# Relative products of an attention kernel: eight queries in three products of 128 rows, value products in two groups

**Profile.** One profiled execution on the slowest core, in us unless ns is written; L12 is line 12 of the kernel. 1 busy time (PEld: TensorE's weight loads), 2 busy tenths in 40 slices (PEclk: granted clock), 3 DMA queues, 4 the chain that ended last, 5 costly groups with the idle time before them and its releaser, 6 DMA issues. The chain is left out here.

```text
span 1148.8 us, 34185 instructions
## 1 busy us (share of the span) xinstructions
PE 1038.7 (90%) x14962; PEld 670.5 (58%) x14962; DVE 689.2 (60%) x1282; ACT 485.7 (42%) x788; POOL 338.8 (29%) x233
## 2 busy tenths in 40 slices
PE   4757978899999989999999989999999989999978
PEld 2216643666556755766557755666557755676645
DVE  5891649464876388554876388654875388503622
ACT  2105720574227622574227622574227622574312
POOL 4410600061323333161323333161322323002424
PEclk9999985899999999999999999999999999999989
DMA  5950431044511454044511354043511354002232
GB/s 118 270 163 22 150 95 54 13 149 117 154 47 35 146 148 121 21 149 110 155 52 37 131 158 126 21 150 107 149 56 43 132 152 131 12 3 86 74 96 71
DMA packets 89187, 115.51 MB, mean 101 GB/s; under 512 B 22320, under 2 KB 67504, under 8 KB 84528
## 3 DMA queue, kind: packets, MB, share of 16 engines
q1 hardware_dynamic: 89040, 113.33, 33.6%
HBM read 78.04 MB, written 35.26 MB: 99 GB/s over the span
## 5 line engine op out<-in xcount | busy, mean ns | idle before, releaser
L627 ACT ACTIVATE probs<-ps 128x512 f32<-128x512 f32 x512 | 294.4, 597 | 166.7 <-PE ps L1180 134.2
L859 DVE TENSOR_REDUCE col_max<-ps 128x2 bf16<-128x1024 f32 x256 | 302.9, 1227 | 60.5 <-PE ps L1152 59.2
L529 POOL TENSOR_TENSOR probs<-probs,spread 128x512 f32<-128x512 f32 x128 | 164.1, 1282 | 460.3 <-DVE probs L876 442.4
L1180 PE MATMUL ps<-qrel,rel 128*128 128x32 bf16 x5120 | 210.2, 194 | 0.0
L645 ACT ACTIVATE probs<-ps 128x512 f32<-128x512 f32 x136 | 81.4, 599 | 299.0 <-PE ps L1243 298.8
L1180 PEld LDWEIGHTS ps<-qrel,rel 128*128 128x128 bf16 x5120 | 180.7, 101 | 0.0
L1196 PE MATMUL ps<-probs,v_ones 128*32 128x256 f32 x2048 | 158.7, 390 | 0.9
L1173 PE MATMUL ps<-qst,kst 128*128 128x64 bf16 x2560 | 130.3, 195 | 10.2 <-DMA qst<-max_rows_by_slot 5.0
L1264 PE MATMUL ps<-probs,wd 128*128 128x512 f32 x272 | 139.3, 600 | 0.0
L1173 PEld LDWEIGHTS ps<-qst,kst 128*128 128x128 bf16 x2560 | 99.3, 99 | 62.4 <-issue 48.1
L1133 PE MATMUL ps<-k_pc,content_op 64*128 64x384 bf16 (+2 forms) x512 | 82.4, 341 | 53.8 <-DVE col_max L859 36.5
(11 more groups left out here) (156 smaller groups left out, 1173.1 us busy)
## 6 DMA issues: line engine op xcount, KB each, us to landing
spread<-combine_rows SPq DMA_DIRECT2D x256, 128.0 KB, 3.1
qrel<-q_rows SPq DMA_DIRECT2D x32, 384.0 KB
qst<-q_rows SPq DMA_DIRECT2D x16, 384.0 KB
kst<-k_rows SPq DMA_DIRECT2D x16, 384.0 KB
kst_far<-k_rows SPq DMA_DIRECT2D x16, 384.0 KB
q_rows<-q_pc SPq DMA_DIRECT2D x8, 384.0 KB, 2.8
k_rows<-k_pc SPq DMA_DIRECT2D x8, 384.0 KB, 2.5
q_rows<-q_even SPq DMA_DIRECT2D x8, 384.0 KB, 3.2
```

Of the source, the lines that this page charges most:

```text
L529: pool.tensor_tensor(inner[:, n % NINNER, :], gated[:, n % NGATED, :], spread[:, n % NSPREAD, :], ALU.mult).then_inc(inner_done, 1)
L627: act.activation(probs[:, u % 2, :, q0:q0 + QG], bank[n % NT].rearrange("p (h q) -> p h q", q=QG), ACT.Exp, scale=SCORE_SCALE).then_inc(ex ...
L859: dve.tensor_reduce(col_max[:, u // (NL // 2), :, u % (NL // 2)], ps[:, pair:pair + 2, :], AX_X, ALU.max).then_inc(group_maxima, 1)
L1180: last = pe.matmul(by_query[:, :, j:j + 2], rel[:, t0:t0 + P], qrel[:, :, q0:q0 + 2], start=False, stop=(j == QG - 2), skip_group_check=True)
```

**Starting point.**

| what | value |
|---|---|
| median of three runs | 1153.23 us |
| profiled execution: its own time, its span | 1150.58 us, 1148.8 us |
| TensorE products / weight loads | 90% / 58% of the span, 14962 each |
| VectorE, ScalarE, GpSimd | 60%, 42%, 29% |
| relative products (L1180) | 5120, 210.2 us busy |
| content products (L1173, near and far tiles) | 4096, 196.4 us busy |
| value products (L1196) | 2048, 158.7 us busy |
| exponentials (L627) | 512, 294.4 us busy, 597 ns each |
| granted TensorE clock | 0.97 of full speed on average |

**Reference program.**

```python
dist = jnp.clip(arange(s)[:, None] - arange(s)[None, :], -128, 128) + 128
rel_pos = rel_emb[dist]                                   # s x s x 8
scores = jnp.einsum('bhqd,bhkd->bhqk', q, k)              # content
scores = scores + jnp.einsum('bhqd,qkd->bhqk', q, rel_pos)  # relative
attn = softmax(scores / sqrt(8))
local_ctx = jnp.einsum('bhqk,bhkd->bhqd', attn, v)        # values
```

**Change tried.** Eight queries (an octet) of all heads now go through three relative products. The 8 classes (query modulo 8) with 48 rows each make 384 rows, laid into three operands of 128 rows; a class that is cut (2 and 5) is accumulated by two products. Each operand has its own table (`rel[m]`), whose groups of rows are the one table shifted by the class; they are loaded at the start. GpSimd orders q's pieces by class, a store per pair of pieces writes them to DRAM, and 20 loads per batch (4 before) read them into `qrel`, which GpSimd fills with zeros at the start. The value products of two quarters go together, after tiles 3 and 7 of each eight. Two buffers now share the place of others (`k_t` that of `x1`, `rest` that of `linear`).

```diff
-        rel = sb("rel", [P, TW], BF16)
+        rel = [sb(f"rel_{m}", [P, TW], BF16) for m in range(len(REL_ROWS))]
-        q_even, q_odd = sb("q_even", [P, 3, S], BF16), sb("q_odd", [P, 3, S], BF16)
+        q_cls = sb("q_cls", [P, 3, CLS, OCT], BF16)
-        qrel = sb("qrel", [P, H, S], BF16)
+        qrel = [sb(f"qrel_{m}", [P, len(rows), H, OCT], BF16) for m, rows in enumerate(REL_ROWS)]
...
+CLS = 8
+OCT = S // CLS
+REL_ROWS = [[(0, 0, 6, 0), (1, 0, 6, 48), (2, 0, 4, 96)],
+            [(2, 4, 2, 0), (3, 0, 6, 16), (4, 0, 6, 64), (5, 0, 2, 112)],
+            [(5, 2, 4, 0), (6, 0, 6, 32), (7, 0, 6, 80)]]
+N_REL = sum(len(rows) for rows in REL_ROWS)
...
-        VALUES = (1, 3, 5, 7)
+        VALUES = {3: (0, 1), 7: (2, 3)}
...
-                store_rows(q_dram[1], q_even[:], False)
-                store_rows(q_dram[2], q_odd[:], False)
+                for r, (pq, _) in enumerate(PIECES):
+                    sp.dma_start(q_cls_dram[:, r].rearrange("c p o -> p c o"), q_cls[:, pq]).then_inc(pieces_stored, 16)
...
+                def issue(to, source):
+                    nonlocal issued
+                    sp.dma_start(to, source).then_inc(stacks_in, 16)
+                    if fed is not None and NSPREAD + issued < BLK:
+                        load_spread(fed, NSPREAD + issued)
+                    issued += 1
...
-                    for t in range(2):
-                        sp.dma_start(qrel[rows, HP * t:HP * (t + 1), :].rearrange("p h q -> p (h q)"),
-                                     rows_of(q_dram[1 + s], t)).then_inc(stacks_in, 16)
-                        spread_next(5 * s + 3 + t)
+                for m, parts in enumerate(REL_ROWS):
+                    for c, r, n, row in parts:
+                        for s in range(2):
+                            issue(qrel[m][row:row + HD * n, c - parts[0][0], HP * s:HP * (s + 1), :].rearrange(
+                                      "p h o -> p (h o)"),
+                                  q_cls_dram[c, r:r + n].rearrange("r (s d a) o -> s r d (a o)", s=2, d=HD)[s])
+            def load_tables():
+                sp.wait_ge(rel_base_done, 1)
+                sp.nop(nofuse=True)
+                for m, parts in enumerate(REL_ROWS):
+                    for c, r, n, row in parts:
+                        sp.dma_start(rel[m][row:row + HD * n, :],
+                                     rel_base[HD * r:HD * (r + n), CLS - 1 - c:CLS - 1 - c + TW]).then_inc(rel_in, 16)
...
             load_stacks(0)
+            load_tables()
             load_maxima(0, 0)
...
-                for parity, dst in enumerate((q_even, q_odd)):
-                    pool.tensor_copy(dst[:, :, parity:S:2], q_pc[:, :, parity:S:2]).then_inc(q_copies_done, 1)
+                by_class = q_pc[:].rearrange("p r (o c) -> p r c o", c=CLS)
+                for half in range(2):
+                    classes = slice(half * CLS // 2, (half + 1) * CLS // 2)
+                    pool.tensor_copy(q_cls[:, :, classes], by_class[:, :, classes]).then_inc(q_copies_done, 1)
...
-                for j in range(0, QG if near(kb, g) else 0, 2):
-                    q0 = QG * g + j
-                    t0 = P * kb - q0 + S - 1
-                    last = pe.matmul(by_query[:, :, j:j + 2], rel[:, t0:t0 + P], qrel[:, :, q0:q0 + 2],
-                                     start=False, stop=(j == QG - 2), skip_group_check=True)
+                for o in range(QG // CLS if near(kb, g) else 0):
+                    octet = QG * g // CLS + o
+                    t0 = P * kb - CLS * octet + S - 1
+                    for m, parts in enumerate(REL_ROWS):
+                        first = CLS * o + parts[0][0]
+                        last = pe.matmul(by_query[:, :, first:first + len(parts)], rel[m][:, t0:t0 + P],
+                                         qrel[m][:, :, :, octet].rearrange("p c h -> p h c"), start=False,
+                                         stop=(o == QG // CLS - 1 and m == len(REL_ROWS) - 1), skip_group_check=True)
...
-                        values(b, n // UNIT - 1, [VALUES.index(n % UNIT)], fed)
+                        values(b, n // UNIT - 1, VALUES[n % UNIT], fed)
```

More of the change, by code:

```diff
@@ L122, in build @@
         ownb = sb("ownb", [P, HD], BF16)
-        piece_mask = sb("piece_mask", [P, 2])
+        piece_mask = sb("piece_mask", [MROW, 2])
         w_router = sb("w_router", [P, E])
@@ L138, in build @@
         h_t = sb("h_t", [P, S])
-        q_t, k_t = sb("q_t", [P, S]), sb("k_t", [P, S])
-        rest = sb("rest", [P, S])
+        q_t = sb("q_t", [P, S])
+        x1 = sb("x1", [P, KB, D])
+        k_t = x1[:].rearrange("p n d -> p (n d)")
         q_pc, k_pc, far_pc = (sb(n, [P, 3, S], BF16) for n in ("q_pc", "k_pc", "far_pc"))
-        q_even, q_odd = sb("q_even", [P, 3, S], BF16), sb("q_odd", [P, 3, S], BF16)
+        q_cls = sb("q_cls", [P, 3, CLS, OCT], BF16)
         q_lead = sb("q_lead", [P, HD, S // HD], BF16)
@@ L178, in build @@
         den_inv = sb("den_inv", [P, KB * H])
-        x1, x_keep = sb("x1", [P, KB, D]), sb("x_keep", [P, KB, D])
+        x_keep = sb("x_keep", [P, KB, D])
         mod_y = sb("mod_y", [P, 1])
@@ L196, in build @@
         weight_sum = sb("weight_sum", [P, KB])
[L199 to L206, removed]
+        RW = TW + CLS
+        rel32 = spare[0:MROW, 0:RW]
+        rel_lead32 = spare[:, RW:RW + TW]
+        wmod = spare[:, 2 * RW:2 * RW + 6 * D]
+        c_t = spare[:, 2 * RW + 6 * D:2 * RW + 6 * D + B]
+        silu_c = spare[:, 2 * RW + 6 * D + B:2 * RW + 6 * D + 2 * B]
+        rel_rest = spare[0:MROW, RW:2 * RW]
+        rel_piece = wmod[0:MROW, 0:RW // 2].bitcast(BF16)
+        rel_base = spare[0:MROW, 2 * RW + 6 * D + 2 * B:2 * RW + 6 * D + 2 * B + RW // 2].bitcast(BF16)
+        EXPERTS_AT = 2 * RW + 6 * D + 2 * B + RW // 2
+        wg32, wu32 = (spare[:, EXPERTS_AT + n * (BLK + 1) * P:EXPERTS_AT + (n + 1) * (BLK + 1) * P].rearrange(
             "p (n i) -> p n i", i=P) for n in range(2))
@@ L213, in build @@
         k_dram = nc.dram_tensor("k_rows", [2, len(PIECES), D, S], BF16, kind="Internal").ap()
-        q_dram = nc.dram_tensor("q_rows", [3, len(PIECES), D, S], BF16, kind="Internal").ap()
+        q_dram = nc.dram_tensor("q_rows", [len(PIECES), D, S], BF16, kind="Internal").ap()
+        q_cls_dram = nc.dram_tensor("q_rows_by_class", [CLS, len(PIECES), D, OCT], BF16, kind="Internal").ap()
         max_dram = nc.dram_tensor("max_rows_by_slot", [2, HP, S], BF16, kind="Internal").ap()
@@ L221, in build @@
         first_in, tables_in, experts_in = sem("first_in"), sem("tables_in"), sem("experts_in")
-        fills_in = sem("fills_in")
+        fills_in, rel_base_done, rel_in = sem("fills_in"), sem("rel_base_done"), sem("rel_in")
         pool_set, vec_set, masks_ready, rel_lead_ready = (
@@ L281, in build @@
                       (qst[rows, s].rearrange("p a q -> p (a q)").bitcast(F32), a["zeros"][0:SLOT - MROW])]
-            fills += [(qrel[rows, HP * t:HP * (t + 1), :].rearrange("p h q -> p (h q)").bitcast(F32),
-                       a["zeros"][0:SLOT - MROW]) for t in range(2)]
             fills += [(dst[rows].rearrange("p a q -> p (a q)").bitcast(F32), a["ones"]) for dst in (kst, kst_far)]
@@ L292, in build @@
         RUNS = [(0, 3, 0, 0), (3, 2, 1, 0), (5, 1, 2, 0)]
-        N_STACK = 10
-        N_STORES = 5 * len(RUNS)
+        N_STACK = 6 + 2 * N_REL
+        N_STORES = 3 * len(RUNS) + len(PIECES)
         N_OPS = 4
@@ L316, in build @@
         SLOTS = FIRST_BLOCK + BLK + 2
-        VALUES = (1, 3, 5, 7)
-        POOL_SETS, VEC_SETS = 3, 3
+        VALUES = {3: (0, 1), 7: (2, 3)}
+        POOL_SETS, VEC_SETS = 4, 3
         FIRST_MAXIMA = (8, 16)
@@ L362, in store_pieces @@
                 sp.wait_ge(q_pieces_done, b + 1)
-                store_rows(q_dram[0], q_pc[:], False)
+                store_rows(q_dram, q_pc[:], False)
                 sp.wait_ge(k_pieces_done, b + 1)
@@ L380, in rows_of @@
                     return source.rearrange("r (s d a) q -> s d r (a q)", s=2, d=HD)[half]
-                def spread_next(i):
-                    if fed is not None:
-                        load_spread(fed, NSPREAD + i)
+                issued = 0
+                def issue(to, source):
[4 more added lines that the diff above has]
+                    issued += 1
@@ L386, in load_stacks @@
                 for s in range(2):
                     rows = slice(SLOT * s, SLOT * s + MROW)
[L388 to L395, removed]
@@ L396, in load_stacks @@
-                    spread_next(5 * s + 2)
-                    for t in range(2):
-                        sp.dma_start(qrel[rows, HP * t:HP * (t + 1), :].rearrange("p h q -> p (h q)"),
-                                     rows_of(q_dram[1 + s], t)).then_inc(stacks_in, 16)
-                        spread_next(5 * s + 3 + t)
-                if fed is not None:
-                    for n in range(NSPREAD + N_STACK, BLK):
-                        load_spread(fed, n)
```

(39 more changed lines are left out.)

**Outcome.** The edit cost 16.9% of the run time.

The changed kernel takes 1346.22 us (median of four runs, 1345.02 to 1353.86), the one before 1152.91 us beside it: a ratio of 1.169 with a 95% interval of 1.164 to 1.174. It is 193 us slower.

A forecast was written before the change was run, and what follows sets the result against it. The prediction took TensorE to bound the kernel where the change acts. It summed 39 + 9 - 2 - 5, about 40 us saved, to 1113 us, and predicted 1114 us with a range of 1098 to 1175.

The forecast's parts named there:

- TensorE bounds the attention stretch: Attention stretch: TensorE sets the pace, a near tile taking 0.74 us; ScalarE needs 0.63 us per exponential and mostly waits.
- It is the product that is paid for and not the column, 31 ns each: Attention's near tiles: products of 64 and of 32 columns both come every 30 to 31 ns, weight load included.
- 39 us from fewer products, 9 from grouping, 2 and 5 given back: 1113 us: Near tiles save 39 us, paired value products 9; ScalarE's limit returns 1 or 2, start-up loads some 5; about 40 net.
- The sixteen more loads per batch just fit ahead of the row maxima; the start pays 5 us: SyncE's queue: 11 us more loads delay first maxima to about 592.6, trip ending about 598 as attention begins; start-up some 5.
- The strongest way to the other side: single elements stream at half rate, 150 ns for an octet, 1185 us: Relative products' moving read: octet 150 ns against 122, near tiles lose 36 us, kernel near 1185; chance of slower 0.35.

**Why the kernel is slower, and where the prediction failed.**

The main cause: a relative product reads its 48 or 64 moving columns as single bf16 elements that lie at least 128 bytes apart (2048 between most that follow each other), and each costs about 1.72 ns. So a product takes 92 ns instead of the 30 to 35 it takes with every other read that was tried, twelve of them 1.10 us instead of the 0.50 of the sixteen they replace, and the 320 tiles that have relative products (near tiles) lose some 0.60 us each. With that read alone made contiguous, the changed kernel took 1106.9 us instead of 1346.2.

- *TensorE bounds the attention stretch.* Right: the tile's 0.60 us show in the total nearly one to one, and ScalarE's idle time before exponentials grew from 134 to 329 us.
- *It is the product that is paid for and not the column, 31 ns each.* This step failed. Products came every 30 to 31 ns with 32 columns read in pairs and with 64 read in a row; the prediction carried this floor over to a read that no product had made. Below the floor the read's price did not show, and above it, it is all there is. With a contiguous read, and with one of every second element, the step is right: 48 and 64 columns 30 ns each. The profile before could not price the new read, but it showed that 31 ns is a floor and no price of a product: near 95 us, at the pace of 1.2 GHz, eight content products took 0.40 us (50 ns each with 64 columns) and sixteen relative ones still 0.50 (31 ns with 32).
- *39 us from fewer products, 9 from grouping, 2 and 5 given back: 1113 us.* Without the scattered read that sum holds to 6 us: 1106.9 us, in one execution. Grouping the value products alone gave 13.7 us, and what is left between 1138.6 and 1106.9 is 32 us for the packing with its loads, the 39 less 7 of the forecast.
- *The sixteen more loads per batch just fit ahead of the row maxima; the start pays 5 us.* Right in kind: TensorE's wait for the maxima grew by 2.4 us in all (5.0 to 7.4), at the start, and in the kernel with the contiguous read, where attentions are shortest, it was 7.2.
- *The strongest way to the other side: single elements stream at half rate, 150 ns for an octet, 1185 us.* That the lone elements are slower was right, the size was not: an octet (eight queries, three products) took 275 ns. Half rate was taken from 64 columns in 30 ns, a floor, as if that were the rate of the read; no row gave the price of a lone element.

The parts against the total: the loss lies in the attentions. From the first to the last of their content, relative and value products the eight take 687 us in the trace, 492 before; all the rest takes 658 and 657. 320 x 0.60 us for the read, less 13.7 for the grouping, plus 2 at the start come to about 181 us of the 193 measured. The other 12 or so go with a lower clock in the attentions: 92 us of them ran at 1.2 GHz, some 9 before. There eight content products take 0.42 us instead of 0.25 (some 47 tiles) and two quarters of values 1.64 instead of 1.01 (some 20 pairs), an estimated 20 us; the grouping, too, saved 20 us within the attentions of its own trace (472 against 492), where 13 were lost again outside. With these two figures the parts come to some 194 us. The clock's mean over the execution does not tell this: seven executions of the kernel before with means of 0.940 to 0.976 took 1147.5 to 1153.1 us.

The write was cleared by itself: with contiguous output columns and the scattered read, products lasted 260 and 288 ns, as with the scattered write. So was the packing: the kernel before, with its 32 columns read as lone elements, took 57 ns a product instead of 31 and 1321.6 us.

The Trainium skill bears on this. "Advanced Engine Details and Errata", Memory Cachelines, states that SBUF has lines of 16 bytes, that at least two accesses to a line are needed for full speed, and that a new line for each access is penalised. The runs agree: elements 4 bytes apart were free, lone ones at least 128 bytes apart cost 1.7 to 1.8 ns each; that the lines are 16 bytes long no run here shows. The same section states that any PSUM pattern that is not contiguous slows products significantly; the runs do not bear this out here, since groups of three and four columns 128 bytes apart were written at 30 ns a product.

**What to carry to other kernels.**

Before a moving operand is rearranged, count how many separate places in SBUF a product reads, not only its columns: a floor (here 30 ns for a product) hides a slow read until there are enough lone elements to rise over it. Keep the columns of one product together in the tile, in runs of neighbours at least; runs of three or four cost next to nothing here. A product's duration gives no warning below the floor: 32 columns in pairs and 48 or 64 in a row all lasted 194 to 196 ns. The price showed only when a kernel made the read, and its cause only when the read alone was changed.

**What the runs showed of the hardware that was not expected.**

The scattered read takes the same time at both levels of TensorE's clock: twelve products 1.10 us at 2.4 and at 1.2 GHz, while content products go from 0.25 to 0.42 us. And a TensorE that is recorded as busy all the time can stay at 1.2 GHz. The windows of the changed kernel's first attention (start and end us, length; busy us and count of products, of weight loads, of VectorE, ScalarE, GpSimd; granted clock; DMA share; GB/s):
```profile
94.00:104.00 10.00, 9.76 (x131) 9.77 (x132) 2.11 (x13) 3.40 (x6) 1.01 (x1) 0.50 0.11 30
104.00:114.00 10.00, 10.00 (x128) 9.03 (x125) 0.50 (x2) 3.76 (x7) 0.00 (x0) 0.50 0.01 2
114.00:124.00 10.00, 10.00 (x170) 8.30 (x163) 0.00 (x0) 5.12 (x9) 0.00 (x0) 1.00 0.01 2
```
The clock had been at 0.50 since 59 us, and TensorE waited for the row maxima until 94.24; from there to 114 us it does near tiles with their slow products and hardly a pause, and still has 0.50; at 114 it has 1.00. The kernel before left the pace of 1.2 GHz some 4 us after its first attention began (the relative products follow the eight content products by 0.40 us at 95.00 and by 0.24 at 96.76).

The three kernels with lone elements spent 92 us (the changed kernel), 236 us (the same with contiguous output columns) and about 180 us (the kernel before with its 32 columns as lone elements) of their attentions at 1.2 GHz, the five others 7 to 19 us. So the scattered read came each time with a second cost, through the clock of all other products. Why the clock stays low, and why the same read came with 92 us in one kernel and 236 in another that took 33 us more, is open.
